# ScalarE subtracts the offset one step later, the regrouping transfers go out on two queues, and unit stores are issued first

**Profiler page.** The page is one execution under the profiler, slowest core; times in us unless marked ns, Lnnn a source line. Parts: engine busy times, 40 slices in busy tenths (PEclk is TensorE's granted clock), DMA queues, the critical chain, the costliest instruction groups (busy, mean ns, idle before and its releaser), DMA issues.

```text
span 2389.1 us, 31585 instructions; the slowest of 8 cores (2374.0 to 2389.1 us)
## 1 busy us (share of the span) xinstructions
PE 2177.6 (91%) x9615; PEld 958.8 (40%) x9664; DVE 1488.3 (62%) x2430; ACT 919.1 (38%) x1213; POOL 315.4 (13%) x292
## 2 busy tenths in 40 slices
PE   4999999998988787878888878989999999999998
PEld 2444444443333333333333333434444444444443
DVE  0686666666556666556665656566666666666664
ACT  1476777776544444344444444431010101010101
POOL 0000000000111111111111111112121212122120
PEclk9999999998879999899999999999999999999999
DMA  9567677767845453535344543774554545454543
GB/s 148 155 178 195 175 226 225 229 199 251 267 116 163 118 165 96 166 105 172 112 141 142 143 152 109 244 244 137 155 154 144 164 135 169 133 170 135 169 139 97
DMA packets 139188, 390.61 MB, mean 163 GB/s; under 512 B 23056, under 2 KB 53776, under 8 KB 130448
## 3 DMA queue, kind: packets, MB, share of 16 engines
q1 hardware_dynamic: 96720, 223.42, 29.7%
q0 software_dynamic: 32000, 131.61, 20.1%
q10 hardware_dynamic: 10304, 33.56, 6.0%
HBM read 239.63 MB, written 158.07 MB: 166 GB/s over the span
## 4 chain that ended last, share of the span: by engine, by line
PE 70%; DVE 8%; issue 8%; DMA 7%; ACT 5%; SPq 1%; POOL 1%; DVEq 0%; ACTq 0%; POOLq 0%; another core or an unknown queue 0%
PE ps L303 8%; PE ps L315 8%; PE ps L450 5%; PE ps L423 5%; PE ps L463 5%; PE ps L458 5%; PE ps L444 4%; PE ps L428 4%; PE ps L414 4%; PE ps L397 4%; DMA w2s<-w2o 4%; PE ps L350 4%; PE ps L356 2%; PE ps L381 2%; PE ps L367 2%
## 5 line engine op out<-in xcount | busy, mean ns | idle before, releaser
L1166 POOL TENSOR_TENSOR r<-x1l,b2r 128x1024 f32<-128x1024 bf16 x64 | 166.1, 2617 | 579.3 <-DMA x1l<-x1s 579.3
L1055 ACT ACTIVATE rsd<-mv,c_eps 128x2 f32<-128x2 f32 x31 | 9.2, 296 | 589.2 <-DVE mv L821 589.2
L397 PE MATMUL ps<-tt,w1w 128*128 128x512 f16 x512 | 144.4, 408 | 93.0 <-ACT snb L1017 93.0
L303 PE MATMUL ps<-wo,z 128*128 128x512 bf16 x940 | 214.1, 386 | 12.4 <-DVE z L647 7.1
L315 PE MATMUL ps<-xb,wg 128*128 128x512 bf16 x938 | 222.1, 379 | 1.2
L1131 POOL DMA_DIRECT2D hqs<-hqt x128 | 96.4, 753 | 861.5 <-DVE hqt L768 833.0
L367 PE MATMUL ps<-tt,w1w 128*128 128x512 f16 x512 | 140.0, 398 | 49.5 <-ACT snc L1049 49.5
L773 DVE TENSOR_TENSOR hqt<-ps,snc 128x512 f16<-128x512 f32 x128 | 88.3, 690 | 141.9 <-ACT snc L1049 141.8
L1049 ACT ACTIVATE snc<-ps,b1o 128x512 f32<-128x512 f32 x128 | 87.7, 685 | 185.3 <-PE ps L397 185.3
L350 PE MATMUL ps<-raw,w1w 128*128 128x512 f16 x512 | 150.5, 422 | 0.0
L303 PEld LDWEIGHTS ps<-wo,z 128*128 128x128 bf16 x960 | 94.0, 99 | 132.6 <-issue 30.5
(11 more groups left out here) (186 smaller groups left out, 3647.5 us busy)
## 6 DMA issues: line engine op xcount, KB each, us to landing
hqs<-hqt POOLq DMA_DIRECT2D x128, 512.0 KB, 3.8
hr<-hqs SPq DMA_DIRECT2D x32, 2048.0 KB, 8.6
xt<-xtm SPq DMA_DIRECT2D x64, 512.0 KB, 8.5
out_d<-r ACTq DMA_DIRECT2D x124, 256.0 KB, 4.1
xb<-xfm POOLq DMA_DIRECT2D x16, 1024.0 KB, 11.9
w1f<-w_d SPq DMA_DIRECT2D x16, 1024.0 KB, 6.0
x1s<-x1st SPq DMA_DIRECT2D x64, 256.0 KB, 9.1
w2f<-w_d POOLq DMA_DIRECT2D x32, 512.0 KB, 5.5
```

The costliest lines, as they stand in the source:

```text
L303: mm = E.matmul(ps[2 + (16 * u + 8 + j) % 3][:, :], zz[:, k, (j // 2) * 128:(j // 2 + 1) * 128], wo[:, k, (j % 2) * 512:(j % 2 + 1) * 512] ...
L397: mm = E.matmul(X[:, :], w[:, S3, k, :], tw[:, 2, k, :], start=False, stop=False, skip_group_check=True)
L1166: E.tensor_tensor(out=r2[n % 3][:, blk, :], in0=x1l[:, blk, :], in1=b2r[:], op=ALU.add).then_inc(sem["xi"], 1)
```

**Timings so far.**

- time, median of 3 runs: 2400.52 us
- lowest and highest of the 3: 2382.51 and 2609.94 us
- time of the profiled execution: 2390.69 us
- span of its slowest core (core 4): 2389.1 us
- spans of the 8 cores: 2374.0 to 2389.1 us
- busy TensorE, VectorE, ScalarE, GpSimd: 91%, 62%, 38%, 13% of the span
- mean granted TensorE clock, core 4: 0.957 of full speed

**Task.**

```python
def fixed_quant(x, width, frac_width):
    scale = jnp.float32(2.0 ** frac_width)
    imax = jnp.float32(2 ** (width - 1) - 1)
    imin = jnp.float32(-2 ** (width - 1))
    return jnp.clip(jnp.round(x * scale), imin, imax) / scale
...
def quantized_linear(x, w, b):
    xq = fixed_quant(x, *ACT_Q)      # (8, 4)
    wq = fixed_quant(w, *W_Q)        # (8, 6)
    bq = fixed_quant(b, *BIAS_Q)     # (8, 6)
    return jnp.einsum('bsi,oi->bso', xq, wq) + bq
...
x = _layernorm(x + _L0_attn_ref(x, ...), axis=-1)   # state-space block
h = quantized_linear(x, w1, b1)                      # 1024 -> 4096
h = jax.nn.relu(fixed_quant(h, *ACT_Q))
x = _layernorm(x + quantized_linear(h, w2, b2), axis=-1)   # 4096 -> 1024
```

**Modification.** ScalarE's subtraction of a slice moves from step 3 + c to step 4 + c of the stage (the first stage keeps 8 + c // 2), and the transpose that reads it from 4 + i to 5 + i. VectorE's clamp is in step 3 + i everywhere (in the first stage it was 4 + i). The sixteen regrouping transfers are all issued in step 12: eight by SyncE, eight by GpSimd with semaphores of their own (`d_rp0`, `d_rp1`), where SyncE issued eight in step 12 and eight in step 13. The operand sums are formed in step 15 and in the first step of the next stage, as the first stage did already. GpSimd issues the unit store to `w2s` ahead of the step's store of `hqt`, where it came behind it.

```diff
@@ -55,7 +55,7 @@
 def regrouped(s):
-    return 256 * ((s + 1) // 2)
+    return 128 * ((s + 1) // 2)
@@ -340,6 +340,7 @@
                         E.wait_ge(sem["d_raw0"], 16)
                     elif g == 0:
                         E.wait_ge(sem[f"d_rg{s % 2}"], regrouped(s))
+                        E.wait_ge(sem[f"d_rp{s % 2}"], regrouped(s))
                     if s == 0 and g >= RES:
                         E.wait_ge(sem[f"d_w1r{g}"], 16)
                     elif s == 0:
@@ -726,7 +727,7 @@
                                         op=ALU.subtract).then_inc(sem["w2t"], 1)
                 for i in range(8):
-                    if n < NB and s + 1 < NS and g == (9 + i // 2 if s == 0 else 4 + i):
+                    if n < NB and s + 1 < NS and g == (9 + i // 2 if s == 0 else 5 + i):
                         if i == 0 and s == 0:
                             E.wait_ge(sem["t16v"], NBLK)
                         elif i == 0:
@@ -736,7 +737,7 @@
                                     rawg[(s + 1) % 2][:, i, :].rearrange("p (f j) -> p f j", f=32)
                                     ).then_inc(sem["tp"], 1)
                 for i in range(8):
-                    if n < NB and s + 1 < NS and g == (4 if s == 0 else 3) + i:
+                    if n < NB and s + 1 < NS and g == 3 + i:
                         if i == 0:
                             E.wait_ge(sem[f"d_raw{(s + 1) % 2}"], 16 * ((s + 1) // 2 + 1))
                         E.tensor_scalar(out=rawg[(s + 1) % 2][:, i, :], in0=rawg[(s + 1) % 2][:, i, :],
@@ -744,10 +745,11 @@
                                         op0=ALU.max, op1=ALU.min).then_inc(sem["rk"], 1)
                 for i in range(4):
-                    s1 = 1 if n in (NG - 1, NG) else s + 1
-                    if n < NB and s1 < NS and n == (NG - 1 + i // 2 if s1 == 1 else NG * s1 - 2 + i // 2):
+                    s1 = (n + 1) // NG
+                    if n < NB and 1 <= s1 < NS and n == NG * s1 - 1 + i // 2:
                         rw, tw = raw[s1 % 2], tt[s1 % 2]
                         E.wait_ge(sem[f"d_rg{s1 % 2}"], regrouped(s1))
+                        E.wait_ge(sem[f"d_rp{s1 % 2}"], regrouped(s1))
                         if i == 1:
                             E.wait_ge(sem["tc"], 4 * s1 + 1)
                         if i == 3:
@@ -998,7 +1000,7 @@
                                      scale=rsd[:, 1, m:m + 1], bias=nmr[:, 1, m:m + 1]).then_inc(sem["x1v"], 1)
                 for c in range(8):
-                    if n < NB and s + 1 < NS and g == (8 + c // 2 if s == 0 else 3 + c):
+                    if n < NB and s + 1 < NS and g == (8 + c // 2 if s == 0 else 4 + c):
                         E.wait_ge(sem["rk"], 8 * s + c + 1)
                         E.activation(out=rawg[(s + 1) % 2][:, c, :], in_=rawg[(s + 1) % 2][:, c, :],
                                      func=AF.Identity, bias=c_sub[:]).then_inc(sem["rs"], 1)
@@ -1125,28 +1127,36 @@
                     E.wait_ge(sem["p1"], n + 1)
                     E.dma_start(out=w1w[10 + n].rearrange("p a k c -> p a (k c)"), in_=w1s[10 + n]
                                 ).then_inc(sem[f"d_w1r{10 + n}"], 16)
+                s, g, j = n // NG, n % NG, (n - 10) // 3
+                if n >= 10 and j < 2 * NG and (n - 10) % 3 == 2:
+                    E.wait_ge(sem["w2t"], 4 * j + 4)
+                    E.dma_start(out=w2s[j], in_=w2o[:, 1:8, :].rearrange("p a c -> p (a c)")
+                                ).then_inc(sem["d_w2s"], 16)
                 if n >= 1:
                     s0, g0 = (n - 1) // NG, (n - 1) % NG
                     E.wait_ge(sem["hqv"], n)
                     E.dma_start(out=hqs[4 * s0:4 * s0 + 4, :, g0, :].rearrange("q p c -> p q c"),
                                 in_=hqt[(n - 1) % 3].rearrange("p q a c -> p q (a c)")
                                 ).then_inc(sem[f"d_hq{(n - 1) % 3}"], 16)
+                if s + 1 < NS and g == 12:
+
+                    E.wait_ge(sem["tp"], 8 * (s + 1))
+                    for tb in (2, 3):
+                        for q in range(4):
+                            c0 = (tb % 2) * 256
+                            E.dma_start(out=raw[(s + 1) % 2][q * 32:(q + 1) * 32, tb // 2, :, c0:c0 + 256],
+                                        in_=ttg[(s + 1) % 2][tb * 32:(tb + 1) * 32].rearrange(
+                                            "p (k q) g j -> p q k (g j)", q=4)[:, q]
+                                        ).then_inc(sem[f"d_rp{(s + 1) % 2}"], 16)
                 if n == 10:
                     for i in range(3):
                         E.wait_ge(sem[f"d_x1s{i}"], stored(NBLK, i))
                         E.wait_ge(sem[f"d_xqs{i}"], storedq(NBLK, i))
                     E.wait_ge(sem["r1v"], 2 * NBLK)
                     E.dma_start(out=w2f[:], in_=w2_d[0]).then_inc(sem["d_w2"], 16)
-                if n < 10:
-                    continue
-                j = (n - 10) // 3
-                if j < 2 * NG and (n - 10) % 3 == 1 and j + 1 < 2 * NG:
+                if n >= 10 and j < 2 * NG and (n - 10) % 3 == 1 and j + 1 < 2 * NG:
                     E.wait_ge(sem["w2a"], j + 1)
                     E.dma_start(out=w2f[:], in_=w2_d[j + 1]).then_inc(sem["d_w2"], 16)
-                if j < 2 * NG and (n - 10) % 3 == 2:
-                    E.wait_ge(sem["w2t"], 4 * j + 4)
-                    E.dma_start(out=w2s[j], in_=w2o[:, 1:8, :].rearrange("p a c -> p (a c)")
-                                ).then_inc(sem["d_w2s"], 16)
             E.wait_ge(sem["d_b2r"], 16)
@@ -1246,10 +1256,10 @@
                         E.wait_ge(sem[f"d_xqs{i}"], storedq(8 * (s + 2), i))
                     E.dma_start(out=rawg[(s + 1) % 2], in_=xqs[(s + 1) * 1024:(s + 2) * 1024, :]
                                 .rearrange("(g p) e -> p g e", p=128)).then_inc(sem[f"d_raw{(s + 1) % 2}"], 16)
-                if s + 1 < NS and g in ((13,) if s == 0 else (12, 13)):
+                if s + 1 < NS and g == 12:
                     E.wait_ge(sem["tp"], 8 * (s + 1))
-                    for tb in (range(4) if s == 0 else (0, 1) if g == 12 else (2, 3)):
+                    for tb in (0, 1):
                         for q in range(4):
                             c0 = (tb % 2) * 256
                             E.dma_start(out=raw[(s + 1) % 2][q * 32:(q + 1) * 32, tb // 2, :, c0:c0 + 256],
```

More of the change, by code:

```diff
@@ L206, in build_nc @@
             "rate1", "rate", "ex", "sp", "decv", "sqv", "lnvv", "rsdv", "silu", "t16v", "x1v", "w1a",
-            "d_raw0", "d_raw1", "d_rg0", "d_rg1", "d_xq00", "d_xq01", "rk0", "rq0", "tp0", "rs", "tp", "d_hq0", "d_hq1", "d_hq2", "d_w2", "d_w2s",
+            "d_raw0", "d_raw1", "d_rg0", "d_rg1", "d_rp0", "d_rp1", "d_xq00", "d_xq01", "rk0", "rq0", "tp0", "rs", "tp", "d_hq0", "d_hq1", "d_hq2", "d_w2", "d_w2s",
             "p1", "p2", "p3", "p4", "p5", "p6", "p7",
```

**Forecast.** TensorE bounds the middle part: 3,584 matmuls need about 775 us at full clock but take 1,001. Terms 80 + 35 + 30 - 5 = 140 us off 2390.7 give 2250 us, range 2205 to 2310 us.

**Effect.** Change in run time: -6.6%.

| | before | after |
|---|---|---|
| time, median | 2394.39 us (2382.51 to 2609.94) | 2237.68 us (2225.99 to 2568.76) |
| ratio to before, 95% interval | | 0.9345 (0.926 to 0.9429) |
| time of the profiled execution | 2390.69 us | 2231.42 us |
| span of its slowest core | 2389.1 us (core 4) | 2229.9 us (core 5) |
| first part, to the first L350 (L351 after), by core | 592.1 to 596.4 us | 591.1 to 594.5 us |

The change made the kernel 6.55% faster. The highest time of each kernel is a run in which the cores of one die had a lower granted clock; the ratio leaves such runs out, the medians count them.

A forecast was written before the change was run, and what follows sets the result against it.

The forecast's parts named there:

- 80 of the 93.0 us of idle time: Middle part, ahead of L397: ScalarE's subtraction one step later finds the clamp done and `snb` ready; 80 us off.
- the first stage would keep part of it: First-stage steps, ahead of L397: part of the 93.0 us wait for `snb` was to stay, so only 80 us off.
- 35 of the 49.5 us of idle time: Middle part, ahead of L367: unit store issued before the `hqt` store starts some 4 us sooner; 35 us off.
- 30 us from a clock that holds better: TensorE's clock, 0.91 from 1000 us on, should with fewer gaps hold nearer to 1.00; estimated at another 30 us.
- 5 us lost to fuller queues and steps: GpSimd's eight regrouping transfers finish close to step 15 and VectorE gets fuller steps; about 5 us against the gain.
- The sum: Whole kernel: 80 + 35 + 30 - 5 = 140 us off 2390.7, so 2250 us.
- The way to the other side: Seven stage changes: GpSimd's regrouping behind the `hqt` store lands late, VectorE stands, some 27 us each; 2440 us, chance 0.03.

**Why the prediction was right.**

The prediction was 2250 us in a range of 2205 to 2310 us, 140 us off; the kernel took 2237.68 us (2394.39 us before, ratio 0.9345, interval 0.926 to 0.9429). The main cause of the gain is the one it named: in the steps that prepare a slice of the next stage's input, ScalarE stood waiting for VectorE's clamp of the same slice, ahead of the drains that TensorE needed. (A drain is ScalarE's copy of a finished product, which frees TensorE to go on: `snb` is the one that the last matmul group of a step waits for, `snc` the one that the third group of the next step waits for.) With the later subtraction (and the steps of clamp, transposes and sums that go with it) alone, the kernel took 2275.16 us (ratio 0.9526), and the first linear layer went from 995.2 to 872.5 us at the median of the cores, 122.7 of the 161.5 us that the whole change took off it. With the subtraction left in its step and only put behind the drain of `snb`, that part took 871.8 us, so the order inside ScalarE's queue is the cause, and not the later step as such.

ScalarE worked its instructions in program order here: in one step of the kernel before, the product that `snb` drains was finished at 1058.06 us, ScalarE stood idle for 3.35 us ahead of the subtraction, which began at 1059.66, and drained the product only at 1061.28, so that the next matmul group began 2.33 us late. The Trainium skill, on its page "PSUM — Partial Sum Buffer", section "Engine vs sequencer instructions", says that the queues of ScalarE, VectorE and GpSimd are strict FIFO. By that rule an early wait holds up all later drains, and the trace agrees with its 3.35 us.

Point by point:

- *80 of the 93.0 us of idle time ahead of the last matmul group of a step, ended by the drain of `snb`.* All 93.0 us went, leaving 1.0 us of another origin. That the first stage would keep part of it was wrong: it had only 0.7 us of it before, and the profiled core has no wait for `snb` left in any stage.
- *35 of the 49.5 us of idle time ended by `snc`, from the store of a unit of second-layer weights, for which ScalarE waits.* The store moved alone took 34.3 us off the first linear layer, and the idle time fell to 15.7 us. In the whole change it fell only to 29.4 us, because GpSimd now also issues eight regrouping transfers at each stage change. Two unit stores that stood right behind them took 10.73 and 10.51 us to land and held TensorE up for 6.49 and 6.27 us; with all transfers on SyncE the same two took 6.98 and 6.97 us, and the idle time was 11.4 to 17.6 us over the cores, against 23.5 to 31.1 us. On top of the later subtraction the store was worth 872.5 - 833.4 = 39.1 us, since with shorter steps ScalarE would otherwise have waited for the store at 31 of 32 units (99.1 us).
- *30 us from a clock that holds better.* This is the term that was most mis-sized. On six of the eight cores, each compared with itself, the first layer became shorter by 40.3 to 49.8 us more than its idle time did, and that is matmuls at a better clock. Between the slowest cores of the two profiles it is about 60 us (TensorE busy 855.40 us before and 795.02 us after, at a granted clock of 0.92 and 0.97), but the slowest core of the kernel before and its neighbour had a granted clock of 0.79 from 602 to 725 us, with less idle time in it than the others, so not all of the 60 us came from the pauses. The estimate took the clock as a fifth of the gain; on the six cores it was 0.25 to 0.30 of it.
- *5 us lost to fuller queues and steps.* Around the two waits that fell, others grew: two matmul groups waited 14.4 and 5.6 us on the slowest core, against 3.0 us in all on the one before; core by core they grew by 2.1 to 16.8 us.
- *The sum.* The idle time as a whole fell by 96.6 to 121.3 us, core by core, 115 us at the median, where 110 were forecast (80 + 35 - 5). That it came out so near is partly luck: the first wait gave some 13 us more than was taken off, and the second some 8 us less at the median of the cores. What the forecast lacked, 140 us against 156.7 us measured, is mostly the clock's.
- *The way to the other side: GpSimd's half of the regrouping lands late, 27 us at each stage change.* It did not happen: no operand sum of the profiled core waited for it, TensorE lost 0.5 us to it, and all pauses of TensorE on that core in the last step of a stage and the first of the next came to 6.49 us at most. The second queue brought no gain that shows: with all sixteen transfers on SyncE, later subtraction and early store kept, the first layer took 833.4 us against 833.7. What one queue costs in waits for regrouped data (26.4 us on VectorE) two queues cost in waits for `hqt` buffers, output buffers that are still being stored (54.6 instead of 29.9 us).

On the second queue the Trainium skill, page "DMA: Bandwidth & Descriptors", section "Issuing engines are not separate DMA queues", says that transfers started by ScalarE, SyncE or GpSimd run on the same 16 DMA engines, and that several issuers only save time in issuing. The trace agrees as to the time of issue: sixteen transfers took SyncE 15.14 us at one stage change; split, eight took SyncE 10.17 us and the other eight GpSimd 4.94 us in the same time. What came of it for the kernel was nothing that shows, and GpSimd's own stores stood behind its eight.

The two parts of the kernel that the change does not touch kept their length (about 593 and 792 us per core), so the whole difference lies in the first linear layer. The effects add up nearly: 122.7 + 34.3 = 157.0 us for the two moves alone, 161.8 us together with the regrouping on SyncE.

**What to carry to other kernels.**

When an engine works in order and serves the bottleneck, look at what its waiting instructions stand ahead of: an instruction that waits for work of the same step belongs behind the drains that the bottleneck needs, or one step later. The price of such a wait is larger than the idle time ahead of the bottleneck shows, if TensorE's clock falls with the pauses (here 40 to 50 us beside some 115 us); count its busy time for the same matmuls as well. Before transfers are given to a second queue, look at what stands behind them there: here GpSimd's own stores did, and the second queue brought no gain that shows.

**What was not expected of the hardware.**

**The clock fell with pauses of only 1.5 to 2.5 us a step.** A window of the kernel before, just after three such steps whose pauses were 1.46, 2.33 and 2.46 us, with a granted clock of 0.98 to 1.00 up to there:

```profile
...
1062.97:1071.79 8.82, 6.36 (x29) 2.68 (x28) 5.74 (x12) 3.68 (x5) 1.30 (x2) 0.98 0.40 119
1071.79:1075.20 3.41, 3.41 (x10) 1.27 (x9) 0.69 (x1) 1.37 (x2) 1.30 (x2) 0.55 0.56 192
1075.20:1080.07 4.87, 3.46 (x18) 1.40 (x15) 3.46 (x5) 2.45 (x4) 0.00 (x0) 1.00 0.18 71
```

For 3.41 us TensorE was granted 0.55, though it was busy all of that time, and then 1.00 again. Four matmuls follow each other in 1.71 us there (427 ns each), and in 0.86 us (215 ns each) at full clock, the levels of 1.2 and 2.4 GHz. The Trainium skill, page "TensorE: Matmul & The Clock Gate", section "What's actually happening", gives the gate these two states, and the trace agrees in these windows. Why the clock fell after the third pause and not after the two before it is not shown. That the pauses as a whole cost clock is: with the subtraction only put behind the drain of `snb`, the first layer became shorter by 26.2 to 41.1 us more than its idle time did, on the six cores that the next paragraph does not concern.

Not all of the clock lost is of this kind. On cores 4 and 5 of the same execution the granted clock was 0.81 for long stretches without any pause; this is core 4:

```profile
...
635.00:676.00 41.00, 41.00 (x158) 16.97 (x156) 25.20 (x38) 27.04 (x34) 3.80 (x5) 0.81 0.50 157
```

The matmuls follow each other every 260 to 264 ns there, at neither of the two levels, while cores 0, 1, 2, 6 and 7 were granted 0.99 to 1.00. No run shows the cause.

The changed kernel also falls to the lower level, where a unit store lands late. Its timeline around one such place:

```profile
...
902.05 4.94 POOL L1147 DMA_DIRECT2D raw<-tt  x8
...
907.55 0.56 POOL L1133 DMA_DIRECT2D w2s<-w2o  x1
...
918.36 1.15 ACT L1046 ACTIVATE w2o<-w2f,c_off 128x1024 f16<-128x1024 f32 x1 [8.10 <-DMA w2s<-w2o]
...
920.23 1.01 PE L368 MATMUL ps<-tt,w1w 128*128 128x512 f16 x2 [6.49 <-ACT snc L1051]
```

Its chain of waits there (start, us, what):

```profile
...
907.55 10.73 DMA w2s<-w2o
...
920.23 1.87 PE ps L368 x4
922.09 1.71 PE ps L376 x4
```

GpSimd issues the eight regrouping transfers from 902.05 on, the unit store comes right behind them at 907.55 and takes 10.73 us, ScalarE waits 8.10 us for it, TensorE 6.49 us, and the matmuls after that run at half clock, 1.71 us for four. Waits of L368 for `snc` come 6 to 8 times on a core, 23.5 to 31.1 us in all; they are the largest part of the idle time that is left, and it was not tried to remove them.

**The same number of transfers took GpSimd less time to issue than SyncE.** In the changed kernel each issues eight regrouping transfers of one size at each of the seven stage changes. On the profiled core GpSimd took 4.93 to 5.23 us for its eight, SyncE 5.54 to 10.17 us.
